# Five chained convolutions on TensorE: halo row taken from the other band, and the order of work in the fill and in the last task

## The diff under test

- Layers 1 and 3 start at row 0. Where they need the source's row -1 they take row 0 of the other band (`seam`), layer 3 now as layer 1; GpSimd's `halo` copy for layer 3 is gone.
- Task 0 of layers 2 and 4 gets row -1 from the other band by 16 products of 128 columns (`first_rows`), as layer 0 did before, ahead of the small part or behind it, with a wait between the two.
- `finish` of VectorE is `step` and `place`; unit 6 has the read-out of task (0, 1) between them. Task (1, 1) is read out half by ScalarE and half by VectorE. Several read-outs and residuals stand ahead of roundings in VectorE's program; on ScalarE `distance(7)`, `distance(12)` and `hidden(0)` stand later.
- In the last task the products end band by band, and VectorE reads band 0 out while band 1 is worked on.

```diff
@@ products
+                last = l == 4 and i == CHUNKS - 1
+                def rounds(end):
+                    if end and last:
+                        return [(0, 0), (1, 0), (0, 1), (1, 1)]
+                    return [(0, 0), (0, 1), (1, 0), (1, 1)]
...
+                        if end and last and (dx, band) == (1, 0):
+                            mm.then_inc(last_band0_done, 1)
...
-                                    if l == 1 and seam:
-                                        pe.matmul(put[HALF * z:HALF * (z + 1), 2 * band + p, 0:PITCH], big_w[lanes, band, dx],
-                                                  seam(src, lanes, 2 * (1 - band) + z, dx),
-                                                  start=begin and dx == 0, stop=end and dx == 1, skip_group_check=True)
...
+                def first_rows():
+                    for dx in range(2):
+                        for band in range(BANDS):
+                            for p in range(2):
+                                for z in range(2):
+                                    lanes = slice(HALF * p, HALF * p + QUAD)
+                                    at = HALF * z + QUAD * flipped(l, band, True)
+                                    mm = pe.matmul(put[at:at + QUAD, 2 * band + p, 0:WB], small_w[lanes, 1 - band, dx],
+                                                   seam(src, lanes, 2 * (1 - band) + z, dx),
+                                                   start=False, stop=False, skip_group_check=True)
+                    return mm
+                def small(begin, end):
+                    if l % 2 == 0 and seam and not begin:
+                        mm = first_rows()
+                        mm.then_inc(seam_done, 1)
+                        pe.wait_ge(seam_done, l // 2 + 1)
...
+                    if l % 2 == 0 and seam and begin:
+                        mm.then_inc(seam_done, 1)
+                        pe.wait_ge(seam_done, l // 2 + 1)
+                        mm = first_rows()
@@ to_shifted
-                    f0 = max(BANK * i, 0 if dr > 0 else (1 - dr) * PITCH if l == 1 else -dr * PITCH)
+                    f0 = max(BANK * i, 2 * PITCH if dr < 0 else PITCH)
...
-                products(l, i, t[l - 1], window, seam if l == 1 and i == 0 else None)
+                products(l, i, t[l - 1], window, seam if i == 0 else None)
@@ to_aligned
-                    skip = 1 if l == 0 and c == 0 and dr < 0 else 0
+                    skip = 1 if c == 0 and dr < 0 else 0
@@ scalar
             lower(6)
-            distance(7)
             sign(6)
             evacuate_shifted(1, 0)
             evacuate_aligned(1)
+            distance(7)
...
             take(11)
-            hidden(0)
             take(12)
+            magnitude(13)
             evacuate_shifted(1, 3)
-            take(13)
+            distance(12)
+            lower(13)
+            sign(13)
             evacuate_shifted(3, 1)
             evacuate_aligned(4)
+            hidden(0)
@@ vector
             clip(7)
-            finish(6)
+            step(6)
             dve.wait_ge(consts_landed, 64)
             evacuate_first(1)
+            place(6)
             finish(7)
+            evacuate_band1(1, SHARED)
...
             clip(9)
+            residual(0)
             finish(8)
-            residual(0)
             finish(9)
             clip(10)
+            evacuate_band1(3, 0)
+            evacuate_first(3)
...
-            evacuate_first(3)
-            evacuate_band1(0)
             posit(10)
             residual(1)
             posit(11)
+            clip(13)
+            evacuate_band1(3, 1)
+            finish(12)
+            residual(2)
+            posit(13)
@@ gpsimd
-                if s == 2:
-                    halo(2)
```

More of the change, by code:

```diff
@@ L46 @@
 FILLING = 4
+SHARED = 1
 WARM = (5, 3, 2)
@@ L179, in build_program @@
         read_out = [sem(f"read_out{l}") for l in range(NCONV)]
-        read_out_band1 = {l: sem(f"read_out{l}_band1") for l in (0, 3)}
+        read_out_band1 = {l: sem(f"read_out{l}_band1") for l in (0, 1, 3)}
         mask_step = {l: sem(f"mask_step{l}") for l in (1, 3)}
         masked = {l: sem(f"masked{l}") for l in (1, 3)}
-        halo_done = {2: sem("halo_done2")}
         doubled = {l: sem(f"doubled{l}") for l in (0, 2)}
@@ L186, in build_program @@
         out_stored = [sem(f"out_stored{n}") for n in range(SLOTS)]
+        last_band0_done = sem("last_band0_done")
         flat_ready = sem("flat_ready")
@@ L291, in wait_for_banks @@
                         pe.wait_ge(read_out_band1[m], j + 1)
+                    elif m == 1 and j == SHARED and band:
+                        pe.wait_ge(read_out_band1[1], 1)
                     elif SIGNALS[m] > 1:
@@ L320, in products @@
                 small_w = w[l][:, BIG:].rearrange("p (b d m) -> p b d m", b=BANDS, d=2)
-                def large(begin, end):
+                last = l == 4 and i == CHUNKS - 1
[3 more added lines that the diff above has]
+                    return [(0, 0), (0, 1), (1, 0), (1, 1)]
+                def large(begin, end):
+                    for dx, band in rounds(end):
+                        lo, n, cols = window(0, dx)
+                        if begin and dx == 0 and band == 1:
+                            wait_for_banks(l, i, 1)
+                            if l == 1:
+                                pe.wait_ge(read_out_band1[0], min(i, CHUNKS - 1) + 1)
+                        for p in range(2):
+                            lanes = slice(HALF * p, HALF * (p + 1))
+                            for z in range(2):
+                                mm = pe.matmul(put[HALF * z:HALF * (z + 1), 2 * band + p, lo:lo + n],
+                                               big_w[lanes, band, dx], cols(src, lanes, 2 * band + z),
+                                               start=begin and dx == 0, stop=end and dx == 1, skip_group_check=True)
+                        if end and last and (dx, band) == (1, 0):
+                            mm.then_inc(last_band0_done, 1)
+                    return mm
@@ L322, in large @@
+                def first_rows():
                     for dx in range(2):
-                        lo, n, cols = window(0, dx)
                         for band in range(BANDS):
[L325 to L328, removed]
                             for p in range(2):
-                                lanes = slice(HALF * p, HALF * (p + 1))
@@ new lines, in first_rows @@
+                    return mm
+                def small(begin, end):
[3 more added lines that the diff above has]
+                        pe.wait_ge(seam_done, l // 2 + 1)
+                    for dx, band in rounds(end):
+                        if begin and dx == 0 and band == 1:
+                            wait_for_banks(l, i, 1)
+                            if l == 1:
+                                pe.wait_ge(read_out_band1[0], min(i, CHUNKS - 1) + 1)
+                        for p in range(2):
+                            for z in range(2):
+                                for quad in range(2):
+                                    odd = quad ^ flipped(l, band, False)
+                                    to = (1 - odd) ^ flipped(l, band, True)
+                                    lanes = slice(HALF * p + QUAD * quad, HALF * p + QUAD * (quad + 1))
+                                    at = HALF * z + QUAD * to
+                                    lo, n, cols = window(-1 if odd else 1, dx)
+                                    if l % 2 and seam and odd:
+                                        pe.matmul(put[at:at + QUAD, 2 * band + p, PITCH:2 * PITCH], small_w[lanes, band, dx],
@@ L334, in large @@
                                                   seam(src, lanes, 2 * (1 - band) + z, dx),
                                                   start=begin and dx == 0, stop=end and dx == 1, skip_group_check=True)
-                                    mm = pe.matmul(put[HALF * z:HALF * (z + 1), 2 * band + p, lo:lo + n],
-                                                   big_w[lanes, band, dx], cols(src, lanes, 2 * band + z),
-                                                   start=begin and dx == 0, stop=end and dx == 1, skip_group_check=True)
@@ L339, in large @@
[L339 to L349, removed]
-                                                       seam(src, lanes, 2 * (1 - band) + z, dx),
-                                                       start=False, stop=False, skip_group_check=True)
-                        mm.then_inc(seam_done, 1)
[L353 to L375, removed]
@@ new lines, in small @@
+                                    mm = pe.matmul(put[at:at + QUAD, 2 * band + p, lo:lo + n],
+                                                   small_w[lanes, band, dx], cols(src, lanes, 2 * band + z),
+                                                   start=begin and dx == 0, stop=end and dx == 1,
+                                                   skip_group_check=True)
```

(69 more changed lines are left out.)

## What the kernel has to compute

```python
x = conv(posit8(x), posit8(W0)) + b0          # layer 0, 16 -> 16 channels, 3x3, 256x256 pixels
for w1, b1, w2, b2 in two_blocks:             # layers 1, 2 and layers 3, 4
    x = conv(relu(conv(x, w1) + b1), w2) + b2 + x
# last block: a bias from the distance q - k of a pixel's row q and column k
rel = tril(q - k)
nd = log(|c * rel| + 1) / (log(|c * pos| + 1) + 1e-6)
x = x + (relu(nd[..., None] * W1 + b1) @ W2 + b2).transpose(2, 0, 1)
```

## The kernel as it stood

| quantity | before |
|---|---|
| median of 3 runs | 464.69 us (464.47 to 465.28) |
| profiled execution, its own time | 463.6 us |
| its span, slowest core | 461.5 us |
| busy PE / ACT / DVE / POOL | 93% / 66% / 61% / 17% |
| chain that ended last | PE 81%, DVE 7%, ACT 6%, DMA 2% |
| TensorE idle behind VectorE's first roundings | 14.2 us |

### One profiled run, no edit

One profiled execution on the slowest core, in us unless ns is written; L12 is line 12 of the kernel. 1 busy time (PEld: TensorE's weight loads), 2 busy tenths in 40 slices (PEclk: granted clock), 3 DMA queues, 4 the chain that ended last, 5 costly groups with the idle time before them and its releaser, 6 DMA issues.

```text
span 461.5 us, 17167 instructions; the slowest of 8 cores (458.0 to 461.5 us)
## 1 busy us (share of the span) xinstructions
PE 428.9 (93%) x7784; PEld 170.8 (37%) x7784; DVE 283.6 (61%) x502; ACT 304.1 (66%) x480; POOL 77.1 (17%) x152
## 2 busy tenths in 40 slices
PE   0687888989999999999999999999999999999994
PEld 0243332324433434334443434433433333343351
DVE  3899697886483756667483848666674415151524
ACT  5897869995676939496776859394957162524420
POOL 0002244001501022121301141102222040112010
PEclk9998999999999999999999999999999999999998
DMA  7832131005233050605132240603020201001205
GB/s 180 253 104 94 50 89 50 3 2 108 81 69 118 21 165 3 184 4 145 44 87 100 49 138 9 179 3 115 5 92 3 92 3 67 29 26 70 85 12 183
DMA packets 15480, 35.92 MB, mean 78 GB/s; under 512 B 2224, under 2 KB 2992, under 8 KB 15408
## 3 DMA queue, kind: packets, MB, share of 16 engines
q1 hardware_dynamic: 15408, 34.83, 25.5%
HBM read 18.05 MB, written 16.78 MB: 75 GB/s over the span
## 4 chain that ended last, share of the span: by engine, by line
PE 81%; DVE 7%; ACT 6%; DMA 2%; issue 1%; SPq 1%; POOL 0%; DVEq 0%; ACTq 0%
PE psum L336 48%; PE psum L372 30%; PE psum L311 4%; DMA x_in<-in_x 2%; ACT dist L514 1%; ACT mag L486 1%; ACT hid L567 1%; DVE mag L684 1%; DVE mag L686 1%; DVE big L679 1%; DVE q L692 1%; DVE mag L681 1%; ACT sgn L503 1%; ACT t L547 1%; ACT low L494 1%
## 5 line engine op out<-in xcount | busy, mean ns | idle before, releaser
L336 PE MATMUL psum<-t,w 64*64 64x512 f32 (+2 forms) x2112 | 232.4, 584 | 0.0
L372 PE MATMUL psum<-t,w 32*32 32x512 f32 (+2 forms) x4224 | 153.0, 587 | 10.7 <-ACT t L532 3.2
L547 ACT ACTIVATE t<-psum,b 128x2048 f32<-128x2048 f32 (+35 forms) x50 | 53.3, 1099 | 121.7 <-PE psum L336 64.6
L336 PEld LDWEIGHTS psum<-t,w 64*64 64x64 f32 x2112 | 77.5, 133 | 147.3 <-issue 144.2
L372 PEld LDWEIGHTS psum<-t,w 32*32 32x32 f32 x4224 | 69.3, 103 | 83.2 <-issue 58.2
L567 ACT ACTIVATE hid<-logs,ml,norm 128x64 f32<-128x64 f32 (+31 forms) x256 | 89.4, 453 | 5.8 <-PE psum L336 5.8
L830 POOL TENSOR_SCALAR t<-t,cst 128x4 f32<-128x4 f32 (+2 forms) x100 | 35.3, 380 | 307.8 <-ACT t L547 230.1
L749 DVE SCALAR_TENSOR_TENSOR o<-psum,b_out,t 128x256 f32<-128x256 f32 (+31 forms) x126 | 51.4, 481 | 40.2 <-PE psum L336 21.5
L717 DVE TENSOR_SCALAR t<-psum,b 128x1024 f32<-128x1024 f32 (+17 forms) x25 | 22.2, 913 | 60.9 <-PE psum L336 32.9
L733 DVE SCALAR_TENSOR_TENSOR t<-psum,b,t 128x512 f32<-128x512 f32 x64 | 43.5, 743 | 15.5 <-PE psum L372 14.6
L667 DVE TENSOR_SCALAR mag<-mag 128x1032 bf16<-128x1032 bf16 (+2 forms) x34 | 17.1, 504 | 39.0 <-ACT mag L486 39.0
(11 more groups left out here) (50 smaller groups left out, 183.2 us busy)
## 6 DMA issues: line engine op xcount, KB each, us to landing
out<-o SPq DMA_DIRECT2D x64, 256.0 KB, 3.8
x_in<-in_x SPq DMA_DIRECT2D x31, 516.0 KB, 6.8
w<-in_w SPq DMA_DIRECT2D x4, 192.0 KB, 7.4
x_in<-in_x SPq DMA_DIRECT2D x2, 258.0 KB, 4.5
raw<-in_w SPq DMA_DIRECT2D x1, 192.0 KB, 3.2
cst<-in_const SPq DMA_DIRECT2D x1, 130.5 KB, 5.9
scl<-in_scalars SPq DMA_DIRECT2D x1, 1.5 KB, 5.9
ml<-in_mlp SPq DMA_DIRECT2D x1, 1.5 KB, 6.0
```

What stands on the lines that cost most here:

```text
L336: mm = pe.matmul(put[HALF * z:HALF * (z + 1), 2 * band + p, lo:lo + n], big_w[lanes, band, dx], cols(src, lanes, 2 * band + z), start=begi ...
L372: mm = pe.matmul(put[at:at + QUAD, 2 * band + p, lo:lo + n], small_w[lanes, band, dx], cols(src, lanes, 2 * band + z), start=begin and dx ...
L547: a = act.activation(t[l][:, slots, PITCH + at:PITCH + at + m], banks(l, i)[:, slots, off:off + m], ACT.Relu, bias=b[:, l:l + 1])
```

## Forecast, written ahead of the run

TensorE runs without a gap from about 109 us, so the kernel's ends decide. Terms 1.2 + 0.6 + 1.4 + 2.7 + 1.6 + 1.4 = 8.9, about 0.5 taken back, 8.4 saved: 456.3 us, range 452.5 to 460.8.

## Timing with the edit

Faster: a run takes 1.7% less time than it did.

| | before | changed |
|---|---|---|
| median | 464.62 us | 456.98 us |
| ratio to before, 95% interval | | 0.9832 (0.9818 to 0.9845) |
| profiled execution, its own time | 463.6 us | 456.74 us |
| its span, slowest core | 461.5 us | 454.8 us |

A forecast was written before the change was run, and what follows sets the result against it.

The forecast's parts named there:

- VectorE's late read-outs: Fill, last two TensorE gaps (layer 3): read-outs now ahead of the rounding, hidden-layer work put off; 2.7 of 3.07 us saved.
- The gaps in the fill: Five TensorE idle times between 28 and 95 us, 9.1 us in all; savings of 1.2, 0.6, 1.4 and 2.7 us.
- the put-off of ScalarE's hidden-layer work: Fill, 5.57 us on ScalarE ahead of one late layer 3 read-out; putting it off is counted within the 2.7 us.
- TensorE's work: First tasks of layers 1 and 3 about 1.4 us shorter each, layers 2 and 4 about 0.6 longer each; net 1.6 saved.
- new gaps of 0.5 us ahead of layer 0: Fill, VectorE nearly full: new gaps before layer 0's tasks should take back about 0.5 us.
- The clock: Small part behind the first gap took 3.21 us instead of 2.33; a shorter gap may avoid the slower clock: 1 us or nothing.
- The end: Behind the last product, VectorE's 2.98 us of work: half now overlaps it, 1.4 us saved.
- the first gap: Fill, 3.18 us until layer 0's row block 1 is read out: shorter ScalarE work and a cut rounding save about 1.2 us.

## Looking back

### Why the prediction was right, and which of its steps were not

The time forecast was 456.3 us, from a saving of 8.4 us; 456.98 us were measured, 7.6 us less than before. The reading that carries it was right: TensorE does not stop after the fill (behind the bias of task (4, 0) the profile of the kernel before shows no gap of TensorE on any core), so only the fill and the end can give time. The main cause of the gain is the order of the work in the fill, VectorE's late read-outs above all, with the last task by band. With those two alone, and row -1 computed as before, the kernel took 456.58 us (ratio 0.9848) and 456.94 us (0.9835) in two measurements; with the row change alone it took 462.84 us (0.9971).

**The gaps in the fill.** The forecast took 1.2, 0.6, 1.4 and 2.7 us out of five idle times of TensorE. On the slowest core they went from 3.18 to 1.72, from 1.50 to 1.10, from 1.39 to nothing, and from 1.74 + 1.33 to 0.19 in the profile of the changed kernel: 1.46, 0.40, 1.39 and 2.88. The first is smaller than it looks. The small part behind that gap takes 3.23 us where 2.33 is its time, at a granted clock of full speed, so 0.9 us of the wait have moved inside it: of the 1.2 us forecast 0.6 came. The profile of the changed kernel shows it, VectorE and TensorE in the timeline of all engines:

```profile
37.74 1.27 DVE L754 TENSOR_SCALAR t<-psum,b 128x1024 f32<-128x1024 f32 x1
...
38.06 3.23 PE L382 MATMUL psum<-t,w 32*32 32x512 f32 x64 [1.72 <-ACT t L546]
```

```profile
38.00:39.00 1.00, 0.94 (x16) 0.21 (x16) 1.00 (x2) 1.00 (x2) 0.85 (x2) 1.00 0.37 149
39.00:40.00 1.00, 1.00 (x41) 0.43 (x34) 0.97 (x3) 1.00 (x2) 0.00 (x0) 1.00 0.08 16
```

(Second fence: stretch in us, busy time and instructions of PE, PEld, DVE, ACT, POOL, then granted clock, DMA share, GB/s.) Band 0's products may start when ScalarE's half is read out; band 1's wait for VectorE's, which ends at 39.01 (37.74 + 1.27). 16 products are recorded in the microsecond before it and 41 in the one after. A line of grouped products hides a wait inside as busy time.

The last two are larger than they look. Both stood inside a small part, between its first 16 products and the other 48. TensorE's timeline before, and then changed, for the first of them:

```profile
71.07 1.09 PE L372 MATMUL psum<-t,w 32*32 32x512 f32 x16
73.91 2.21 PE L372 MATMUL psum<-t,w 32*32 32x512 f32 x48 [1.74 <-DVE t L717]
76.05 7.10 PE L336 MATMUL psum<-t,w 64*64 64x512 f32 x64
```

```profile
66.88 2.34 PE L382 MATMUL psum<-t,w 32*32 32x512 f32 x64 [0.19 <-POOL t L885]
69.15 7.10 PE L341 MATMUL psum<-t,w 64*64 64x512 f32 x64
```

From the start of the small part to the large one it was 76.05 - 71.07 = 4.98 us and is 69.15 - 66.88 = 2.27; for the second it was 4.56 and is 2.33. So the two read-outs ahead of the rounding brought 4.9 us, or 4.7 with the new 0.19 us of idle time taken off, where 2.7 were forecast from gaps of 3.07: the small part that was cut by the wait took 1.09 + 2.21 us instead of 2.34. This is the largest single term of the gain. The forecast also gave the put-off of ScalarE's hidden-layer work as a reason for it. The gaps were ended by VectorE's read-outs, and no run put that work back alone, so a share of it in the gain is not shown.

**TensorE's work.** The forecast said 1.6 us net less of it, and this step failed. Against the kernel with row -1 computed as before but all else changed, core 0 shows the terms. The first task of layer 1 got shorter as expected, 5.47 us instead of 6.81. That of layer 3 hardly did: together with the small part of the task ahead of it, 7.58 us instead of 7.88, as 16 of its products were split in two of 129 and 254 columns. Where the forecast took 1.4 us off, 0.3 came. The added products cost 0.72 us in layer 2 and 0.8 in layer 4, where 0.6 each was forecast. The sum is about -0.1 us instead of -1.6. And of the 1.3 us in layer 1 only 0.36 were left at the large part of the next task, where TensorE waits for the read-outs by ScalarE and VectorE. So with the old order the row change was worth 1.4 us, though the halo's gap of 1.39 us went and two tasks got shorter, and with the new order, where the halo copy lies behind other work of TensorE, 0.6 us or nothing.

**The new wait.** The forecast expected new gaps of 0.5 us ahead of layer 0, for want of VectorE's roundings. There is one of 0.31. The larger one lay elsewhere: ScalarE's hidden-layer work, put behind the read-outs, ends at 93.34 us, and TensorE, ready for layer 4's first task, stands idle for 1.95 us until then. The forecast had counted its deferral as a gain only. With 15 of its 16 operations left out the kernel took 452.96 us (ratio 0.9761), 2.8 to 3.3 us less than the changed one: that is what the wait costs. Most of it need not be there. The kernel waits for the hidden layer ahead of the whole task, while only the bias products read it, and they come behind the large part, 3.6 us later (91.99 to 95.58 us on core 0, whose clock stayed at full speed). Without the gap they would start at about 93.44 - 1.95 + 3.6 = 95.1 us, and the hidden layer is done at 93.34. So a wait put ahead of the bias products alone would find it done; that this gives the same 2.8 to 3.3 us is an estimate from these rows, which no run tested.

**The clock.** Before, TensorE's granted clock fell to 0.50 (1.2 GHz) behind its 3.18 us of idle time on six of eight cores. The forecast gave 1 us or nothing for its going away. In the windows of the kernel before, and then of the changed kernel (columns as above):

```profile
42.00:43.00 1.00, 1.00 (x32) 0.00 (x0) 0.90 (x2) 1.00 (x4) 0.79 (x1) 0.50 0.00 0
43.00:44.00 1.00, 1.00 (x20) 0.30 (x8) 0.97 (x2) 0.38 (x1) 0.00 (x0) 0.50 0.72 144
```

```profile
94.00:95.00 1.00, 1.00 (x12) 0.47 (x8) 0.92 (x3) 1.00 (x2) 0.66 (x1) 0.50 0.00 0
95.00:96.00 1.00, 1.00 (x11) 0.44 (x8) 1.00 (x1) 1.00 (x2) 1.00 (x1) 0.50 0.00 0
```

The fall did go where it was and came again behind the new wait: 5.36 us for a large part instead of 3.67, on five of eight cores. From the first float32 product to the bias of task (4, 0) the kernel before took 75.2 to 75.6 us on those six cores and 74.0 on the other two, the changed one 69.9 on five and 68.2 on three. A clock that costs 1.4 us on six cores was exchanged for one that costs 1.7 on five. The Trainium skill, page "TensorE: Matmul & The Clock Gate", section "HAM oscillation — how this bites in real kernels", says that a wait of TensorE can drop its clock, so that the work behind it starts slow. The trace agrees: 0.50 granted behind a gap of 1.95 us.

**The end.** Forecast 1.4 us. With the last task as before, the changed kernel took 458.53 us (ratio 0.9879 against 0.9822 and 0.9832), and the stretch behind TensorE's last product 6.15 us instead of 4.60 and 4.37. So the term was 1.6 to 1.8 us by the traces, and the time shows 2.2 to 2.6.

In sum, terms that came out larger (the late read-outs by 2 us, the end, the clock behind the first gap, which the sum had left out) and smaller (TensorE's work by 1.5, the first gap by 0.6) and a wait that was not foreseen (about 3 us) made up for each other. That the total came within 0.8 us of the forecast is in part luck; the mechanism, the order of the work in the fill, was right.

### What to carry to other kernels

Where an engine is saturated after its pipeline has filled, look at what releases each of its gaps in the fill, and move that work ahead; a shorter task ahead of a gap can be lost in the gap, as 1.0 of 1.3 us were here. Measure a gap by the distance from the start of the cut group to the start of the next one, not by the idle time alone. When a piece of work is put off to free such a read-out, work out the new date of its own consumer, which comes earlier by all that was gained, and let the consumer wait only ahead of the instructions that read the result. Cutting a product in two to leave out a row can cost on small tiles what the row saves: price it from a row with the same split.

### What the runs showed that was not expected

- A small part of 64 recorded products in float32 with 16 of its products split (129 and 254 columns in place of 383) took no less than the unsplit one: with the small part ahead of it 4.81 us (55.96 to 60.77) against 4.39 (54.41 to 58.80), though a quarter of the columns of the others was gone.
- In the changed kernel an idle time of 1.94 to 2.01 us was followed by a granted clock of 0.50 on five cores and of full speed on three, in the same execution. Without the row change the clock fell behind a first gap of 1.85 us on 9 of 16 cores of two traces and behind the later one of about 2 us on 3, with one core in both; in the changed kernel behind the later one on 10 of 16.
- From the first float32 product to the bias of task (4, 0) eight cores agreed within 0.02 us (65.97 to 65.98) in the kernel with the hidden layer cut, where no wait lowered the clock.
